# One table of slots for the side work of two attentions: score maxima, side products and sums placed anew

## What was changed

All slot numbers now stand in one table for each layer. Three of the 16 tiles of maxima (13, 14, 15) are made at the begin of the unit that uses them (slots 2, 4, 7), the other 13 in the unit before, at listed slots between 9 and 38. `nB`, which turns maxima 8 to 15, moves from slot 1 to 10 or 11. The side products and the adds get listed slots; in layer 3 no add is left over for the next unit, in layer 1 one is (slot 41 is the next unit's begin). `keep_after` goes from 4 to 5 in layer 1; `invert_after` goes from 6 to 4 in layer 3. Groups and kept pairs are as they were. The number of instructions of each kind is unchanged. The first unit still makes its maxima 8 to 15 in slots 0 to 7.

```diff
+L1_PLAN = Plan(
+    groups=(3, 3, 4), pairs_kept=5,
+    side=dict(t1=7, nB=10, o0=12, o1=16, o2=24, t0=29, o3=32, nA=33, e0=37, e1=38),
+    own=(2, 4, 7),
+    ahead=(9, 10, 12, 14, 18, 23, 27, 28, 31, 32, 32, 35, 38),
+    sums=(6, 7, 10, 13, 16, 16, 22, 22, 22, 23, 27, 28, 34, 36, 37, 37, 39, 41),
+    keep_after=5, invert_after=6, last_t0=25)
+
+L3_PLAN = Plan(
+    groups=(5, 5), pairs_kept=8,
+    side=dict(q0=1, q1=3, k0=4, k1=5, kc=6, v0=8, t1=9, o0=10, nB=11, v1=14, v2=17, o1=18, v3=25, v4=27, t0=29, nA=31, o2=34, o3=37, e0=38, e1=39),
+    own=(2, 4, 7),
+    ahead=(9, 10, 12, 14, 17, 20, 22, 26, 28, 31, 33, 35, 38),
+    sums=(9, 11, 12, 14, 17, 17, 20, 20, 25, 26, 29, 30, 31, 33, 37, 39, 39, 39),
+    keep_after=4, invert_after=4, last_t0=29)
...
-        self.sums_of_slot = collections.defaultdict(list)
-        for begin, end in zip([0] + self.group_ends, self.group_ends):
-            added = [pair for pair in range(begin, end) if pair % KEY_CHUNKS > 0]
-            self.sums_of_slot[2 * end - 3] += added[:-SUMS_BESIDE_VALUES]
-            self.sums_of_slot[2 * end + 1] += added[-SUMS_BESIDE_VALUES:]
-        self.totals_slots = {"t1": 2 * groups[0] + 1, "t0": SLOTS_OF_BLOCK + 2 * groups[0] + 1}
...
-def score_slot(m):
-
-    return 8 + 2 * m
-
-
-OWN_SCORES = range(8, 16)
-
-
-def side_slots(a, first, following):
-
-    at = {}
-    at["nB"], at["t1"] = 8 if first else 1, a.totals_slots["t1"]
-    for j, name in enumerate(a.parts):
-        n = 2 + j + (first and j >= 6)
-        at[name] = n + (n >= at["t1"])
-    at["o0"], at["o1"] = 16, 19
-    at["t0"], at["nA"] = a.totals_slots["t0"] if following else 23, 25
-    at["o2"], at["o3"] = 29, 33
-    at["e0"], at["e1"] = 36, 38
+OWN_OF_FIRST = {8 + n: n for n in range(8)}
+
+
+def scores_at(a, unit, following, n):
+
+    own = OWN_OF_FIRST if is_first(unit) else a.plan.own
+    yield from ((0, m) for m, slot in own.items() if slot == n)
+    if following:
+        yield from ((1, m) for m, slot in a.plan.ahead.items() if slot == n)
+
+
+def side_slots(a, following):
+
+    at = dict(a.plan.side)
+    if not following:
+        at["t0"] = a.plan.last_t0
     return at
...
-KEEP_AFTER = 4
-INVERT_AFTER = 6
...
-        if is_first(unit) and n < len(OWN_SCORES):
-            largest(dve, a, unit, OWN_SCORES[n])
         if following:
             if project.dve is not None:
                 project.dve(dve, unit + 1, 1 - u, n)
-            for m in range(16):
-                if score_slot(m) == n:
-                    largest(dve, a, unit + 1, m)
+        for ahead, m in scores_at(a, unit, following, n):
+            largest(dve, a, unit + ahead, m)
```

More of the change, by code:

```diff
@@ L1713 @@
 SUMS_OF_BLOCK = KEY_CHUNKS - 1
-SUMS_BESIDE_VALUES = 4
 Q_PARTS = ("q0", "q1", "k0", "k1", "kc")
@@ L1784, in read_at_begin, with __init__ @@
         return self.read + (self.shift + (bank != self.shift % 2)) // 2
-class Attention:
-    def __init__(self, nc, sb, psum, sem, projected, gate, pairs_kept, groups, out_t=None):
-        self.gate = gate
-        self.group_ends = [b * KEY_CHUNKS + end for b in range(BLOCKS_PER_BATCH) for end in itertools.accumulate(groups)]
-        self.sums_of_slot = collections.defaultdict(list)
-        for begin, end in zip([0] + self.group_ends, self.group_ends):
-            added = [pair for pair in range(begin, end) if pair % KEY_CHUNKS > 0]
-            self.sums_of_slot[2 * end - 3] += added[:-SUMS_BESIDE_VALUES]
-            self.sums_of_slot[2 * end + 1] += added[-SUMS_BESIDE_VALUES:]
-        self.totals_slots = {"t1": 2 * groups[0] + 1, "t0": SLOTS_OF_BLOCK + 2 * groups[0] + 1}
-        self.pairs_kept = pairs_kept
+class Plan:
+    def __init__(self, groups, pairs_kept, side, own, ahead, sums, keep_after, invert_after, last_t0):
+        self.group_ends = [b * KEY_CHUNKS + end for b in range(BLOCKS_PER_BATCH) for end in itertools.accumulate(groups)]
+        self.pairs_kept, self.side, self.last_t0 = pairs_kept, side, last_t0
+        self.keep_after, self.invert_after = keep_after, invert_after
+        self.own = {16 - len(own) + i: n for i, n in enumerate(own)}
+        self.ahead = dict(enumerate(ahead))
+        self.sums = collections.defaultdict(list)
+        for pair, n in zip((pair for pair in range(SLOTS_OF_UNIT // 2) if pair % KEY_CHUNKS), sums):
+            self.sums[n].append(pair)
@@ L1802, in __init__ @@
+class Attention:
+    def __init__(self, nc, sb, psum, sem, projected, gate, plan, out_t=None):
+        self.gate, self.plan = gate, plan
+        self.pairs_kept = pairs_kept = plan.pairs_kept
         self.pt_slots = 2 * pairs_kept
@@ L1833, in __init__, with by_slot @@
         self.first_order = list(self.parts + ("nA",))
-        self.order = self.by_slot(("nB", "t1", *self.parts, *FIRST_OUT, "t0", "nA", *LAST_OUT), False)
-        self.order_of_first = self.by_slot(self.order, True)
+        self.order = self.by_slot(("nB", "t1", *self.parts, *FIRST_OUT, "t0", "nA", *LAST_OUT))
         self.prologue = Uses(self.first_order, 0, 0, 0, 0)
-    def by_slot(self, names, first):
-        slots = side_slots(self, first, True)
+    def by_slot(self, names, following=True):
+        slots = side_slots(self, following)
         return sorted(names, key=lambda name: slots[name])
@@ L1850, in cycle @@
         done, read = self.uses_before(unit)
-        return Uses(self.order_of_first if is_first(unit) else self.order, done, read, len(self.first_order), unit * 16 + 16)
+        return Uses(self.order, done, read, len(self.first_order), unit * 16 + 16)
     def last(self, unit):
         done, read = self.uses_before(unit)
-        names = ["nB", "t1", *FIRST_OUT, "t0", *LAST_OUT, *OWN_FIRST]
+        names = self.by_slot(("nB", "t1", *FIRST_OUT, "t0", *LAST_OUT, *OWN_FIRST), False)
         return Uses(names, done, read, len(self.first_order), unit * 16 + 16)
@@ L1970, in scores_pe @@
     ins.then_inc(a.scored, 1)
-def score_slot(m):
-    return 8 + 2 * m
-OWN_SCORES = range(8, 16)
-def side_slots(a, first, following):
-    at = {}
-    at["nB"], at["t1"] = 8 if first else 1, a.totals_slots["t1"]
-    for j, name in enumerate(a.parts):
-        n = 2 + j + (first and j >= 6)
-        at[name] = n + (n >= at["t1"])
-    at["o0"], at["o1"] = 16, 19
-    at["t0"], at["nA"] = a.totals_slots["t0"] if following else 23, 25
-    at["o2"], at["o3"] = 29, 33
-    at["e0"], at["e1"] = 36, 38
-    return at
-KEEP_AFTER = 4
-INVERT_AFTER = 6
+OWN_OF_FIRST = {8 + n: n for n in range(8)}
[8 more added lines that the diff above has]
+        at["t0"] = a.plan.last_t0
+    return at
 def attention_pe(pe, chip, a, unit, u, uses, project, mask=None, following=True):
-    slots = side_slots(a, is_first(unit), following)
+    slots = side_slots(a, following)
     pe.wait_ge(a.k_doubled, unit * 96 + 96)
@@ L2036, in side_work @@
                 side_pe(pe, chip, a, uses, name, unit, u if name[0] in "oet" or name == "nB" else 1 - u, project)
-        if is_first(unit) and n < len(OWN_SCORES):
-            scores_pe(pe, a, unit, u, OWN_SCORES[n], mask, uses, project)
-        if following:
-            for m in range(16):
-                if score_slot(m) == n:
-                    scores_pe(pe, a, unit + 1, 1 - u, m, mask, uses, project)
-    begins = [0] + a.group_ends[:-1]
+        for ahead, m in scores_at(a, unit, following, n):
+            scores_pe(pe, a, unit + ahead, 1 - u if ahead else u, m, mask, uses, project)
+    begins = [0] + a.plan.group_ends[:-1]
     for pair in range(SLOTS_OF_UNIT // 2):
@@ L2068, in attention_act @@
         row, rows = key_chunk(c)
-        if n == SLOTS_OF_BLOCK + KEEP_AFTER:
+        if n == SLOTS_OF_BLOCK + a.plan.keep_after:
             keep_block(act, a, unit, 0)
-        if n == KEEP_AFTER and not is_first(unit):
+        if n == a.plan.keep_after and not is_first(unit):
             keep_block(act, a, unit - 1, 1)
@@ L2187, in attention_dve @@
         for name in ("t1", "t0"):
-            if slots[name] + INVERT_AFTER == n:
+            if slots[name] + a.plan.invert_after == n:
                 invert_totals(dve, a, number(unit, {"t1": -1, "t0": 0}[name]), int(name[1]))
-        if is_first(unit) and n < len(OWN_SCORES):
-            largest(dve, a, unit, OWN_SCORES[n])
         if following:
@@ L2194, in attention_dve @@
                 project.dve(dve, unit + 1, 1 - u, n)
-            for m in range(16):
-                if score_slot(m) == n:
-                    largest(dve, a, unit + 1, m)
+        for ahead, m in scores_at(a, unit, following, n):
+            largest(dve, a, unit + ahead, m)
         if n == 1 and not is_first(unit):
-            for pair in a.sums_of_slot[SLOTS_OF_UNIT + 1]:
+            for pair in a.plan.sums[SLOTS_OF_UNIT + 1]:
                 add_sums(dve, a, unit - 1, 1 - u, pair)
-        for pair in a.sums_of_slot[n]:
+        for pair in a.plan.sums[n]:
             add_sums(dve, a, unit, u, pair)
     if not following:
-        for pair in a.sums_of_slot[SLOTS_OF_UNIT + 1]:
```

(5 more changed lines are left out.)

## What the kernel has to compute

```python
q, k, v = split_heads(...)              # head size 64; layer 1: 4 heads, layer 3: 16 heads
k = concatenate([k, mem_k], axis=2)     # 1024 keys and 154 keys of the context
v = concatenate([v, mem_v], axis=2)
dots = einsum('bhid,bhjd->bhij', q, k) * scale      # 2 batches, 1024 queries
attn = softmax(dots, axis=-1)           # layer 1 with a mask on the context's keys
out = einsum('bhij,bhjd->bhid', attn, v)
out = out.transpose(0, 2, 1, 3).reshape(b, n, h * d)
x = x + tanh(gate) * (out @ Wo + bo)
```

## The kernel as it stood

| what | value |
|---|---|
| median of three runs | 3158.97 us |
| profiled execution's own time, span of its trace | 3159.5 us, 3157.8 us |
| mean granted TensorE clock | 0.929 of full speed |
| TensorE busy | 2734.1 us (87%) |
| VectorE busy | 1888.8 us (60%) |
| ScalarE busy | 1127.2 us (36%) |
| layer 1 attention, first and last score or value product | 410.1 to 694.6 us |
| layer 3 attention, first and last score or value product | 1583.5 to 2764.3 us |

### Its profile

The page is one execution under the profiler, slowest core; times in us unless marked ns, Lnnn a source line. Parts: engine busy times, 40 slices in busy tenths (PEclk is TensorE's granted clock), DMA queues, the critical chain, the costliest instruction groups (busy, mean ns, idle before and its releaser), DMA issues. The chain is left out here.

```text
span 3157.8 us, 44360 instructions
## 1 busy us (share of the span) xinstructions
PE 2734.1 (87%) x13516; PEld 1931.0 (61%) x13517; DVE 1888.8 (60%) x3076; ACT 1127.2 (36%) x2323; POOL 541.6 (17%) x614
## 2 busy tenths in 40 slices
PE   6796868886997989999689999999999999979887
PEld 4696544436885779999455555555555555446665
DVE  4413578756555354443567777777777777674443
ACT  1232544431311224544334444444444444411111
POOL 0132110001442200000200000000000000006776
PEclk7698889996998879999789999999999999979999
DMA  1343010003232010000011111111111011024655
GB/s 41 106 142 120 0 33 22 22 11 123 85 105 90 1 41 28 27 13 1 24 25 24 29 23 28 27 30 28 37 22 30 21 30 25 13 67 136 159 145 122
DMA packets 151850, 161.98 MB, mean 51 GB/s; under 512 B 40594, under 2 KB 121334, under 8 KB 151478
## 3 DMA queue, kind: packets, MB, share of 16 engines
q1 hardware_dynamic: 114038, 102.40, 11.6%
q0 software_dynamic: 21280, 34.11, 4.6%
q10 hardware_dynamic: 16416, 24.12, 2.2%
HBM read 114.16 MB, written 27.51 MB: 45 GB/s over the span
## 5 line engine op out<-in xcount | busy, mean ns | idle before, releaser
L2083 ACT ACTIVATE l3a_pt<-l3a_banks 128x512 f32<-128x512 f32 (+2 forms) x640 | 363.5, 596 | 461.3 <-PE l3a_banks L2030 457.0
L2164 DVE TENSOR_REDUCE l3a_maxima<-l3a_banks 128x1 f32<-128x1178 f32 x256 | 353.3, 1382 | 175.3 <-PE l3a_banks L1967 174.6
L2214 DVE TENSOR_TENSOR l3a_sums<-l3a_sums,l3a_pt 128x1024 f32<-128x1024 f32 (+2 forms) x288 | 377.6, 1311 | 19.8
L2029 PE MATMUL l3a_banks<-l3a_q,l3a_k 128*128 128x512 f32 (+2 forms) x640 | 294.2, 460 | 4.4 <-ACT l3a_pt L2083 2.8
L2017 PE MATMUL l3a_banks<-l3a_pt,l3a_v 128*64 128x512 f32 (+2 forms) x1280 | 287.3, 595 | 0.0
L1967 PE MATMUL l3a_banks<-l3a_k,l3a_q 128*128 128x512 f32 (+1 forms) x768 | 205.6, 377 | 78.9 <-DVE l3a_maxima L2164 78.7
L2030 PE MATMUL l3a_banks<-l3a_q,l3a_k 72*128 72x512 f32 (+5 forms) x640 | 256.6, 401 | 0.0
L2244 POOL TENSOR_TENSOR l3a_out_t<-l3a_out,l3a_shared 128x512 f32<-128x512 f32 x32 | 54.4, 1701 | 1134.0 <-DMA l3a_shared<-l3a_inverse 1134.0
L1967 PEld LDWEIGHTS l3a_banks<-l3a_k,l3a_q 128*128 128x128 f32 x768 | 134.9, 195 | 154.9 <-DVE l3a_maxima L2164 134.6
L2017 PEld LDWEIGHTS l3a_banks<-l3a_pt,l3a_v 128*64 128x64 f32 (+2 forms) x1280 | 88.9, 137 | 170.1 <-issue 153.3
L2029 PEld LDWEIGHTS l3a_banks<-l3a_q,l3a_k 128*128 128x128 f32 (+2 forms) x640 | 117.9, 184 | 106.1 <-issue 60.9
(11 more groups left out here) (582 smaller groups left out, 5360.7 us busy)
## 6 DMA issues: line engine op xcount, KB each, us to landing
l3f_w<-in_L_ffn_w SPq DMA_DIRECT2D x96, 256.0 KB, 3.7
l0f_w<-in_L_ffn_W ACTq DMA_DIRECT2D x12, 1024.0 KB, 6.6
l1f_w<-in_L_ffn_W ACTq DMA_DIRECT2D x18, 512.0 KB, 4.4
l2f_w<-in_L_ffn_w SPq DMA_DIRECT2D x16, 512.0 KB, 4.5
l3a_q<-l3a_q SPq DMA_DIRECT2D x64, 128.0 KB
l3a_k<-l3a_k SPq DMA_DIRECT2D x64, 128.0 KB, 2.3
l3a_shared<-l3a_inverse SPq DMA_DIRECT2D x64, 128.0 KB, 3.0
l0f_w<-in_L_ffn_W SPq DMA_DIRECT2D x4, 1024.0 KB, 7.3
```

Source lines behind the costliest of these rows:

```text
L2029: pe.matmul(a.st_bank[0:rows, n % 2, :], a.k1[:, u, h, row:row + rows], a.q1[:, u, h, queries], start=True, stop=False)
L2083: act.activation(a.pt[0:rows, a.pt_slot(u, n), :], a.st_bank[0:rows, n % 2, :], ACT.Exp, bias=bias, scale=scale).then_inc(a.exped, 1)
L2164: dve.tensor_reduce(a.maxima[:, m:m + 1], banks.rearrange("p a b -> p (a b)")[:, 0:KEYS], AX.X, ALU.max).then_inc(a.maxed, 1)
L2214: dve.tensor_tensor(total, total, a.pt[0:rows, slot:slot + 2, :].rearrange("p h q -> p (h q)"), ALU.add).then_inc(a.summed, 1)
```

## A guess before measuring

The prediction took TensorE to set the pace in both attentions, standing still for VectorE. Some 55 us from layer 3 and about 5 us from layer 1 gave 3159 - 60 = 3099 us, range 3060 to 3148 us.

## Timing with the edit

New time over old: 0.9543, so faster.

| | before | after |
|---|---|---|
| median | 3159.98 us (4 runs) | 3016.32 us (4 runs, 3010.27 to 3020.99) |
| ratio after / before | | 0.9543, 95% interval 0.952 to 0.9566 |
| span of the trace | 3157.8 us | 3019.3 us |
| layer 1 attention, first score tile to last value product | 285.0 us | 270.5 us |
| layer 3 attention, the same | 1180.8 us | 1054.9 us |

Of the 138.5 us between the two traces, 125.9 us are in the attention of layer 3 and 14.5 us in that of layer 1; the rest of the program moved by 2 us.

A forecast was written before the change was run, and what follows sets the result against it.

The forecast's parts named there:

- The bottleneck and the loop: Both attentions: TensorE sets the pace but waits for VectorE through one buffer; a tile costs at least 2.28 us.
- The size of the saving in layer 3: Layer 3 attention: 40 to 50% of 152 us of waits back, near 3.7 us a unit, some 55 us in 15 units.
- The wait sum: Layer 3, 1640 to 2710 us: TensorE's weight loads wait 121.7 us for the tile before, 14.5 for `q`, 16.2 for `kc`; 152 us.
- The 16.2 us: Layer 3 attention: loads of `kc` side products wait 16.2 us for VectorE's subtractions.
- that share: Layer 3: only 40 to 50% of 152 us returns, as VectorE holds about 41 us of work in slots 8 to 39.
- The cause named: Both attentions: 16 tiles in consecutive slot pairs, subtractions delayed by four carried adds; spreading over 16 of 20 pairs removes waits.
- Layer 1: Layer 1 attention: 4 units with the same loop should give about 5 us.
- The way to the slower side: Adds at slot 39 hold up VectorE's strict order: 1 us more in each of 20 units, about 3180 us; slower chance 0.10.

## Review

### Why the kernel became 144 us faster, and why the prediction of 60 us was wrong

The main cause: with the tiles of maxima, the adds and the side products each placed where the other engine has work, TensorE hardly waits for VectorE any more. In 15 units of layer 3 the time fell by 116 us, from 1113 to 997. TensorE's idle time fell by 88 us, from 101 to 13, and the waits of its weight loads for VectorE (tiles, side products and `nA` / `nB`) from 180.7 to 29.8 us. The other 28 us are busy time of TensorE, 1011.7 us before and 983.9 after. No work was removed: over the whole attention of layer 3 both traces have 4653 products, and there the busy time fell by 36 us and the idle time by 90.

Where those 28 us come from is only estimated. Up to 10 us are the lower clock (below). The rest fits the ends of products: in the rows below, products that take 0.40 us start every 0.24 us, so each standstill hides another 0.16 us at the end of the product before it. There were some 110 standstills fewer, which makes 18 us. No run shows this by itself, and of the 36 us over the whole attention some 8 stay open.

- **The bottleneck and the loop: right.** The prediction said that TensorE sets the pace and stands still for VectorE in a loop through one buffer of 2.28 us a tile. With each reduction cut from 1382 to 688 ns and the old order kept, the kernel fell from 3160 to 3027 us; with the new order the same cut gave only 21 us. So the standstill was VectorE's, and the change took nearly all of it away.
- **The size of the saving in layer 3: wrong, and this is the step that failed.** The prediction took 40 to 50% of a wait of 152 us, which would be 61 to 76 us, and then put only 3.7 us a unit, 55 us (36%), into its sum. Measured: 126 us over the whole attention of layer 3, and 116 us over those 15 units. The loads' waits for VectorE fell by 151 us of 181, or 83%; those for ScalarE grew from 26 to 47 us, and no product waited for ScalarE in those 15 units after the change. The wait sum was also too small: `k` waits of 6.7 us and the 12.8 us of the transposed maxima at the weight loads were left out, and the stretch began late. The 16.2 us that it put down to `kc` were waits of the `v` parts.
- **Why that share was taken: a wrong reading of VectorE's load.** The prediction argued that 41 us of adds and reductions in slots 8 to 39, nearly as much as TensorE has there, would keep TensorE waiting. Here a nearly full VectorE did not hold TensorE up: in the unit after, cut into eight stretches of 8.3 us, VectorE is busy for 5.99 to 8.18 us, and TensorE for 66.05 of 66.4 us. Nor was the sum of the loads' waits the measure to take a share of. TensorE's idle time, 101 us in those 15 units, is the standstill itself, and nearly all of it could be had.
- **The cause named: only in part.** The prediction leaned on the spread of the 16 tiles. With these alone in their new slots the kernel took 3131 us, a gain of 30 us (there the rows of maxima had to stand right behind their tiles, which cost some of it). The side products' new slots alone gave nothing (3157.5 us). But taken out of the finished change, the tiles cost 135 us, the adds 49 us and the side products 97 us, 281 us in sum for a gain of 144. And three tiles at the begin with the other 13 in every second slot from 8 to 32 gave 3145 us: where the 13 stand carries the gain, not the move of three tiles out of the crowd. Whether an even spread up to slot 38 would do as well as the listed slots was not tried, nor which pairing of tile, add and side product makes each place right.
- **Layer 1: mis-sized.** It was put at 5 us; its stretch fell from 285.0 to 270.5 us, and with layer 1 put back the kernel took 3033.8 us, 17 us more than with both.
- **A term that was missing: TensorE's clock.** In layer 3 before, a wait of 1.71 us stands ahead of a fall of the granted clock, from 1.00 to 0.50 at about 2247.2 us. The same products then came every 0.43 instead of 0.24 us, as the timeline of the kernel before shows:

```profile
2244.46 0.40 PE L2029 MATMUL l3a_banks<-l3a_q,l3a_k 128*128 128x512 f32 x1
2244.70 0.40 PE L2030 MATMUL l3a_banks<-l3a_q,l3a_k 128*128 128x512 f32 x1
2246.80 1.02 PE L1967 MATMUL l3a_banks<-l3a_k,l3a_q 128*128 128x512 f32 x3 [1.71 <-DVE l3a_maxima L2164]
...
2248.26 0.63 PE L2030 MATMUL l3a_banks<-l3a_q,l3a_k 72*128 72x512 f32 x1
2248.69 0.63 PE L2029 MATMUL l3a_banks<-l3a_q,l3a_k 128*128 128x512 f32 x1
```

  Not every such wait was followed by the low clock: after one of 1.73 us, ahead of a product at 2173.37 us, the clock stayed at 1.00 and products kept coming every 0.24 us. Over the 15 units the granted clock was at 1.2 GHz for 29 us before and 8.5 us after, which is an estimated 10 us of the 116 at most. The Trainium skill ("TensorE: Matmul & The Clock Gate", section "HAM oscillation — how this bites in real kernels") tells of a kernel in which long waits for DMA between groups of products bring the low clock back, at half speed. The trace agrees on nearly half speed (0.43 against 0.24 us) and on a wait ahead of it; the wait here is for another engine, and shorter than those of the page.
- **The way to the slower side: did not come.** The prediction priced strict order at 1 us more per unit, because adds at slot 39 wait for that slot's exponential. VectorE waited 3.6 us in all of layer 3 for ScalarE in its adds.

### What to carry to other kernels

When two engines with 91% and 77% of a loop alternate through one small buffer, take the idle time of the fuller engine as the first estimate of what a new order can give back, and don't discount it for the other engine's load: here 88 of 101 us of idle time vanished, at the same work, and the time fell by 116 us, more than the idle time. Standstills cost more than themselves; the estimates above put it down to the clock and to the overlap of products. Judge the placement as a whole: parts that gave 30 us and nothing alone gave 144 us together, and later moves of one or two tiles by eye cost up to 27 us or gained nothing that could be told. The Trainium skill ("Perfetto Trace Analysis", section "Optimization Strategy") says that interleaving regimes in which the most contended engine changes may help. The unit before fits this only in part: VectorE's load swung between 4.20 and 8.49 us a stretch and was evened out to 5.99 to 8.18 us, but TensorE was the busier engine in every stretch, before and after.

### What the runs showed of the hardware that was not expected

Short waits can cost more than their own length. In layer 1, moving two tiles lengthened TensorE's idle time by 12 us and the stretch by 27 us; TensorE's busy time grew by 15 us for the same products, while the time at 1.2 GHz went from 32 to 66 us. With three tiles at the begin and the other 13 in every second slot, the time at 1.2 GHz was 115 us over both layers (layer 1 and the 15 units of layer 3), against 40 us in the kernel after. That is an estimated loss of at most 57 against 20 us, 37 of the 128 us that this order lost. TensorE's busy time in the two stretches grew by 56 us and its idle time by 74 us.
